# First LSTM's gates as three float32r products, with a remainder taken by VectorE

### Which function is being tuned?

```python
def gnn_lstm(x, adj, ...):                       # x: 128 graphs x 128 nodes x 128 features
    h = relu(adj @ (x @ Wg0 + bg0))
    h = relu(adj @ (h @ Wg1 + bg1))
    for p in 1, 2, 3, 4:                         # one LSTM for each window length p
        wins = h[:, :nw * p].reshape(B * nw, p, H)
        last = lstm_last(Wih[p-1], Whh[p-1], bih[p-1], bhh[p-1], wins)
        h[:, idx] = last                         # every p-th node is replaced
    return h
# LSTM step: i, f, g, o = split(x_t @ Wih.T + h @ Whh.T + b)
#            c = sigmoid(f) * c + sigmoid(i) * tanh(g);  h = sigmoid(o) * tanh(c)
# p = 1: one step from a zero state, so only x @ Wih[0].T counts, and gates i, g and o.
y = layernorm(x + gnn_lstm(x, adj, ...))
return layernorm(y + batchnormed_gnn(y, adj, ...))
```

### Which lines change?

The gates' f32 product becomes three float32r products that add up in one PSUM bank: rounded weights times rounded input, the weights' remainder times rounded input, rounded weights times the input's remainder. ScalarE's ReLU writes the rounded input (`h1_hi`); VectorE reads the same PSUM bank, takes the ReLU again and subtracts the rounded input (`h1_lo`). The front bank is free, and the gates start, only after that second reader. VectorE splits the weights `wih1` at the head of `prepare_back`. `h1_lo` lies over `h0T`, and several small tiles move or go to make room; the warm-up at the start becomes 8 f16 products of 512 columns in place of 24 float32r products of 200. VectorE's `lin0 biased` waits for the gates that read `h1_lo` in the half before. The scheduler gets the new operations, durations and waits, and a table `AHEAD_OP` of 93 offsets for single operations, so the orders on all engines differ.

```diff
@@ lstm_product
                 if p == 1:
                     if gate == "i":
-                        wait(pe, ("mix1", "out", k), g, h)
+                        wait(pe, ("mix1", "low", k), g, h)
                         if k == 0:
-                            pe.wait_ge(sem_loaded, 16 * LOADS)
+                            pe.wait_ge(sem_wih, 2)
...
-                    signal(mm(to[:], wih1_sb[:, GATES_FIRST.index(gate), :], h1T[:, k, :], start=True, stop=True),
-                           op, h)
+                    w = [t[:, GATES_FIRST.index(gate), :] for t in (wih1_hi, wih1_lo)]
+                    mm(to[:], w[0], h1_hi[:, k, :], start=True, stop=False)
+                    mm(to[:], w[1], h1_hi[:, k, :], start=False, stop=False)
+                    signal(mm(to[:], w[0], h1_lo[:, k, :], start=False, stop=True), op, h)
                     return
@@ front_product
-                        wait_earlier(pe, ("mix1", "out", 1 if alone else n), g, h, 1)
+                        wait_earlier(pe, ("mix1", "low", 1 if alone else n), g, h, 1)
...
-                            wait(pe, ("mix1", "out", 0), g, h)
+                            wait(pe, ("mix1", "low", 0), g, h)
@@ warm-up on TensorE
-            pe.wait_ge(sem_zeros, 2)
-            for _ in range(3 * WARM_UP):
-                mm(gate_bank[0][0][:, 0:200], zeros[:, 0:P], zeros[:], start=True, stop=True)
+            pe.wait_ge(sem_zeros, 1)
+            keep_warm(gate_bank[0][0], WARM_UP)
@@ VectorE
             def prepare_back():
 
+                ve.tensor_copy(wih1_hi[:], wih1_stage).then_inc(sem_wih, 1)
+                dve.wait_ge(sem_wih, 1)
+                ve.tensor_tensor(wih1_lo[:], wih1_stage, wih1_hi[:].bitcast(F32), ALU.subtract).then_inc(sem_wih, 1)
                 dve.wait_ge(sem_wr, 16)
...
+                elif op[1] == "low":
+                    n = op[2]
+                    wait(dve, ("mix1", "out", n), g, h)
+                    signal(ve.scalar_tensor_tensor(out=h1_lo[:, n, :].rearrange("p (t b) -> p t b", b=4),
+                                                   in0=front_to(g, h, n)[:].rearrange("p (b t) -> p t b", b=4),
+                                                   scalar=0.0, in1=h1_hi[:, n, :].bitcast(F32).rearrange("p (t b) -> p t b", b=4),
+                                                   op0=ALU.max, op1=ALU.subtract), op, h)
                 else:
                     stage, _, n = op
                     wait(dve, (stage, "product", n, 0 if stage == "lin0" else 3), g, h)
+                    if stage == "lin0":
+                        wait_earlier(dve, (LSTM_JOBS[n], "gate", "o"), g, h, 1)
@@ the scheduler
-    ("mix0", "product", 0, 0): (1, ("mix1", "out", 1)),
...
+    ("mix0", "product", 0, 0): ((1, ("mix1", "low", 1)), (5, ("back", "z", 3))),
...
+AHEAD_OP = {
+    ('PE', 'front', ('mix0', 'product', 0, 1)): 0.35,
...
+}
```

More of the change, by code:

```diff
@@ L1 @@
+import math
 from contextlib import ExitStack
@@ L9 @@
 F16 = mybir.dt.float16
+F32R = mybir.dt.float32r
 ALU = mybir.AluOpType
@@ L39, in matmul_us, with seen_us @@
     return passes * (columns / 2.4 + 2.5) / 1e3
-MIX_US = 2 * matmul_us(2 * P, 1)
+def seen_us(columns, passes):
+    return passes * (columns / 2.3 + 2.5) / 1e3
+MIX_US = 2 * matmul_us(2 * P + 7, 1)
 WIDE_US = 2 * matmul_us(2 * BANK, 1)
@@ L75, in front_stage @@
                        ("ACT", (stage, "out", n), scalar_us(BANK, 0) + (0.04 if stage == "lin0" else 0), after))
-            bank_free = (stage, "biased" if stage == "lin0" else "out", n)
+            if stage == "mix1":
+                ops.append(("DVE", (stage, "low", n), vector_us(BANK), [(stage, "out", n)]))
+            bank_free = (stage, {"lin0": "biased", "mix1": "low"}.get(stage, "out"), n)
     return ops
@@ L100, in lstm_stage @@
             for gate in gates:
-                after = [("mix1", "out", job[2])] if gate == "i" else []
+                after = [("mix1", "low", job[2])] if gate == "i" else []
                 after += [(prev, "act", gate)] if job[2] == 1 else []
-                ops.append(("PE", (job, "gate", gate), WIDE_US, after))
+                ops.append(("PE", (job, "gate", gate), matmul_us(BANK, 3), after))
         elif job[2] == 0:
             for gate in gates:
-                ops.append(("PE", (job, "gate", gate), matmul_us(n, 3), [(prev, "low")]))
+                ops.append(("PE", (job, "gate", gate), seen_us(n, 3), [(prev, "low")]))
         else:
             for gate in "igf":
-                ops.append(("PE", (job, "input", gate), matmul_us(n, 3), [(prev, "act", bank_reader(prev, gate))]))
+                ops.append(("PE", (job, "input", gate), seen_us(n, 3), [(prev, "act", bank_reader(prev, gate))]))
             for gate in "ig":
@@ L114, in lstm_stage @@
             ops.append(("PE", (job, "gate", "f"), matmul_us(n, 3), []))
-            ops.append(("PE", (job, "input", "o"), matmul_us(n, 3), [(job, "act", "i")]))
+            ops.append(("PE", (job, "input", "o"), seen_us(n, 3), [(job, "act", "i")]))
             ops.append(("PE", (job, "gate", "o"), matmul_us(n, 3), []))
@@ L174, in signal_of @@
         return "front_product"
+    if what == "low":
+        return "front_low"
     return "front_biased" if what == "biased" or op[0] == "lin1" else "front_out"
@@ L190 @@
 EARLIER = {
-    ("mix0", "product", 0, 0): (1, ("mix1", "out", 1)),
[L192 to L197, removed]
+    ("mix0", "product", 0, 0): ((1, ("mix1", "low", 1)), (5, ("back", "z", 3))),
+    ("mix1", "out", 0): ((1, (LSTM_JOBS[0], "gate", "o")),),
+    ("mix1", "out", 1): ((1, (LSTM_JOBS[1], "gate", "o")),),
+    ("lin0", "biased", 0): ((1, (LSTM_JOBS[0], "gate", "o")),),
+    ("lin0", "biased", 1): ((1, (LSTM_JOBS[1], "gate", "o")),),
+    (LSTM_JOBS[0], "gate", "i"): ((2, (LSTM_JOBS[-1], "act", "o")),),
+    (LSTM_JOBS[0], "act", "o"): ((2, (LSTM_JOBS[-1], "hidden")),),
+    (LSTM_JOBS[0], "high"): ((2, ("back", "tokens", 1, 1)),),
+    ("back", "tokens", 0, 0): ((1, ("back", "z_stats", 3)),),
 }
-SIGNAL_US = {"PE": {"ACT": 0.21, "DVE": 0.2}, "ACT": {"PE": 0.29, "DVE": 0.16},
+SIGNAL_US = {"PE": {"ACT": 0.21, "DVE": 0.2, "PE": 4.0}, "ACT": {"PE": 0.29, "DVE": 0.16},
              "DVE": {"PE": 0.18, "DVE": 0.13, "ACT": 0.13, "POOL": 0.16}, "POOL": {"DVE": 0.2}}
@@ L212 @@
 AHEAD_LAST = {("back", 3): 0.15, ("front", 1): 0.1, ("back", 1): -0.2, ("front", 0): -0.05, ("odd", 0): -0.05}
+AHEAD_OP = {
+    ('PE', 'front', ('mix0', 'product', 0, 1)): 0.35,
+    ('PE', 'front', ('mix0', 'product', 0, 3)): 0.05,
+    ('ACT', 'front', ('mix0', 'out', 1)): -1.25,
+    ('PE', 'front', ('lin0', 'product', 0, 0)): -0.7,
+    ('DVE', 'front', ('lin0', 'biased', 0)): -0.45,
+    ('ACT', 'front', ('lin0', 'out', 0)): -0.5,
+    ('PE', 'front', ('lin0', 'product', 1, 0)): -0.3,
+    ('PE', 'front', ('lin1', 'product', 0, 0)): -0.55,
+    ('PE', 'front', ('lin1', 'product', 1, 2)): 0.2,
+    ('DVE', 'front', ('mix1', 'low', 0)): -0.3,
+    ('PE', 'front', ('mix1', 'product', 1, 0)): -0.15,
+    ('PE', 'even', (('lstm', 1, 0), 'gate', 'i')): -0.5,
+    ('PE', 'even', (('lstm', 1, 0), 'gate', 'o')): 1.7,
+    ('DVE', 'even', (('lstm', 1, 0), 'high')): 0.45,
+    ('PE', 'even', (('lstm', 1, 1), 'gate', 'i')): -0.2,
+    ('PE', 'even', (('lstm', 1, 1), 'gate', 'g')): -0.6,
+    ('ACT', 'even', (('lstm', 1, 1), 'tanh')): -0.15,
+    ('DVE', 'even', (('lstm', 1, 1), 'high')): -0.1,
+    ('PE', 'even', (('lstm', 2, 0), 'gate', 'g')): -0.15,
+    ('DVE', 'even', (('lstm', 2, 0), 'new')): -0.1,
+    ('DVE', 'even', (('lstm', 2, 0), 'hidden')): -1.85,
+    ('DVE', 'even', (('lstm', 2, 0), 'low')): -0.85,
+    ('PE', 'even', (('lstm', 2, 1), 'high', 'g')): -0.25,
+    ('PE', 'even', (('lstm', 2, 1), 'input', 'o')): -0.6,
+    ('ACT', 'even', (('lstm', 2, 1), 'act', 'f')): -0.7,
+    ('ACT', 'even', (('lstm', 2, 1), 'act', 'o')): 0.4,
+    ('ACT', 'even', (('lstm', 3, 0), 'act', 'i')): -0.5,
+    ('DVE', 'even', (('lstm', 3, 0), 'high')): -0.05,
+    ('PE', 'even', (('lstm', 3, 1), 'input', 'g')): -0.7,
+    ('PE', 'even', (('lstm', 3, 1), 'high', 'i')): -0.95,
+    ('PE', 'even', (('lstm', 3, 1), 'gate', 'g')): -0.55,
+    ('DVE', 'even', (('lstm', 3, 1), 'cell')): 0.15,
+    ('ACT', 'even', (('lstm', 3, 1), 'tanh')): -0.4,
+    ('DVE', 'even', (('lstm', 3, 1), 'hidden')): 1.55,
+    ('DVE', 'even', (('lstm', 3, 1), 'low')): 1.95,
+    ('PE', 'even', (('lstm', 3, 2), 'high', 'i')): -0.2,
+    ('DVE', 'even', (('lstm', 4, 0), 'new')): -0.2,
+    ('DVE', 'even', (('lstm', 4, 0), 'low')): -0.2,
+    ('PE', 'even', (('lstm', 4, 1), 'input', 'f')): -0.25,
+    ('ACT', 'even', (('lstm', 4, 1), 'act', 'i')): -1.1,
+    ('PE', 'even', (('lstm', 4, 2), 'input', 'g')): -1.1,
+    ('PE', 'even', (('lstm', 4, 2), 'input', 'o')): -0.1,
+    ('PE', 'even', (('lstm', 4, 3), 'input', 'g')): -0.45,
+    ('ACT', 'even', (('lstm', 4, 3), 'act', 'i')): -0.85,
+    ('ACT', 'even', (('lstm', 4, 3), 'tanh')): -0.6,
+    ('PE', 'odd', (('lstm', 1, 0), 'gate', 'i')): -0.15,
```

(84 more changed lines are left out.)

### What does the profiler show before the change?

How to read it: one execution, slowest core, us unless ns; L and a number is a source line. 1 busy time by engine, 2 the same in 40 slices (tenths; PEclk the granted TensorE clock), 3 DMA queues, 4 the chain that set the end, 5 groups by cost and what they waited for, 6 DMA issues and landing times.

```text
span 849.5 us, 15294 instructions
## 1 busy us (share of the span) xinstructions
PE 813.4 (96%) x4872; PEld 518.7 (61%) x4872; DVE 704.7 (83%) x1795; ACT 592.9 (70%) x1186; POOL 68.0 (8%) x58
## 2 busy tenths in 40 slices
PE   9999999999999999999999999999999988999984
PEld 7666666666666666666666676666665654333442
DVE  5577979887988788878987898898889887577995
ACT  4577767776777677767776777677777752991488
POOL 0000000000000000000000000000000001000674
PEclk9999999999999999999999999999999989999998
DMA  5100010012001100110011001010010101244245
GB/s 194 46 26 1 21 55 1 27 49 76 2 26 49 74 0 25 49 70 4 25 49 54 20 25 50 26 51 25 26 50 5 47 25 51 87 136 147 76 155 192
DMA packets 17691, 44.94 MB, mean 53 GB/s; under 512 B 2032, under 2 KB 3184, under 8 KB 17520
## 3 DMA queue, kind: packets, MB, share of 16 engines
q1 hardware_dynamic: 17648, 44.39, 14.6%
HBM read 27.61 MB, written 16.78 MB: 52 GB/s over the span
## 4 chain that ended last, share of the span: by engine, by line
PE 75%; DVE 11%; issue 9%; ACT 4%; POOL 0%; ACTq 0%; DVEq 0%; POOLq 0%
PE gate_bank L731 15%; PE gate_bank L732 14%; PE gate_bank L716 8%; PE gate_bank L747 6%; PE gate_bank L757 6%; PE front_bank L643 3%; PE back_bank L689 3%; PE front_bank L654 3%; DVE bn L941 3%; PE front_bank L648 3%; PE front_bank L660 3%; PE gate_bank L740 3%; ACT z L859 2%; PE back_bank L697 1%; PE back_bank L699 1%
## 5 line engine op out<-in xcount | busy, mean ns | idle before, releaser
L731 PE MATMUL gate_bank<-h_hi,w_hi 128*128 128x256 f16 (+2 forms) x528 | 165.4, 313 | 5.9 <-DVE h_lo L1034 4.4
L809 ACT ACTIVATE gate_i<-gate_bank,lstm_bias 128x256 f32<-128x256 f32 (+2 forms) x176 | 100.0, 568 | 98.4 <-PE gate_bank L757 76.6
L732 PE MATMUL gate_bank<-h_hi,w_lo 128*128 128x256 f16 (+2 forms) x528 | 164.8, 312 | 0.0
L809 ACT ACTIVATE gate_o<-gate_bank,lstm_bias 128x512 f32<-128x512 f32 (+2 forms) x176 | 99.6, 569 | 31.7 <-PE gate_bank L757 22.6
L747 PE MATMUL gate_bank<-h_lo,w_hi 128*128 128x256 f16 (+2 forms) x384 | 117.6, 306 | 0.0
L731 PE MATMUL gate_bank<-s_hi,w_hi 128*128 128x256 f16 (+2 forms) x384 | 112.8, 302 | 2.2 <-DVE s_hi L1031 2.1
L732 PE MATMUL gate_bank<-s_hi,w_lo 128*128 128x256 f16 (+2 forms) x384 | 112.6, 302 | 0.0
L1018 DVE SCALAR_TENSOR_TENSOR gate_f<-gate_o,gate_f 128x512 f32<-128x512 f32 (+2 forms) x176 | 93.8, 539 | 20.0 <-ACT gate_f L815 17.8
L809 ACT ACTIVATE gate_g<-gate_bank,lstm_bias 128x256 f32<-128x256 f32 (+2 forms) x176 | 99.6, 566 | 4.4 <-PE gate_bank L740 2.0
L757 PE MATMUL gate_bank<-s_lo,w_hi 128*128 128x256 f16 (+2 forms) x384 | 100.4, 302 | 0.3 <-DVE s_lo L1034 0.3
L815 ACT ACTIVATE gate_f<-cell 128x512 f32<-128x512 f32 (+2 forms) x176 | 88.0, 507 | 9.3 <-DVE cell L1009 3.6
(11 more groups left out here) (162 smaller groups left out, 1571.6 us busy)
## 6 DMA issues: line engine op xcount, KB each, us to landing
x_front<-in_x SPq DMA_DIRECT2D x16, 512.0 KB, 4.1
rows_sb<-in_x SPq DMA_DIRECT2D x16, 512.0 KB, 3.3
x_kept<-normed_sb SPq DMA_DIRECT2D x16, 512.0 KB, 2.7
z<-x_kept SPq DMA_DIRECT2D x16, 512.0 KB, 3.7
out<-z SPq DMA_DIRECT2D x15, 512.0 KB, 3.1
z<-in_wr SPq DMA_DIRECT2D x1, 1536.0 KB, 6.4
out<-z SPq DMA_DIRECT2D x2, 256.0 KB, 2.2
wih_sb<-in_wih SPq DMA_DIRECT2D x1, 192.0 KB, 2.5
```

What stands on the lines that cost most here:

```text
L731: mm(dst, w[0], v[0], start=start, stop=False)
L732: mm(dst, w[1], v[0], start=False, stop=False)
L809: ins = activation(acts[gate][h][:, 0:n], gate_bank[h][bank_of(job, gate)][:, 0:n], ACT.Tanh if gate == "g" else ACT.Sigmoid, bias=lstm_bi ...
```

### How fast was the old version?

| | before |
|---|---|
| median of 3 runs | 850.24 us |
| profiled execution, own time | 851.29 us |
| span of its trace | 849.5 us |
| TensorE (PE) busy | 813.4 us, 96% |
| VectorE (DVE) busy | 704.7 us, 83% |
| ScalarE (ACT) busy | 592.9 us, 70% |
| granted TensorE clock, mean share of full speed | 0.987 |
| chain that ended last: PE, DVE, issue, ACT | 75%, 11%, 9%, 4% |

### Faster or slower?

New time over old: 0.9887, so faster.

The changed kernel takes 840.32 us (median of 4 runs, 840.05 to 841.75) against 850.06 us before (849.80 to 850.81): a ratio of 0.9887, with a 95% interval of 0.987 to 0.9905, so 9.7 us faster. The two profiled executions lie 10.8 us apart, because the one before took 1.2 us more than its median.

What follows compares the result with a forecast made beforehand. The prediction took TensorE to bound the kernel, as long as VectorE keeps up. Its terms summed as 850.2 - 18 + 7 + 3 = 842 us; it predicted 841 us, range 831 to 851.

Steps and rivals of the forecast that it cites:

- 18 for the gates: First LSTM on TensorE: three float32r products cut a gate from 0.86 to 0.64 us; 96 gates save 20.6 us, 18 counted.
- 7 for a wait at the start: At the start, TensorE waits until about 23 us for the first remainder, behind VectorE's weight splitting: 7 us lost.
- 3 for VectorE's new load: 32 remainders add 22 us to VectorE, 86% to about 91%; 3 us of new TensorE waits, new orders taking some back.
- What bounds the kernel: Between 64 and 340 us TensorE is busy 272.88 of 276 us; shortening its list counts while VectorE keeps up.
- The rival: Gates: at even half the warm-up's time per column, a gate takes 0.87 us, nothing saved, 860 us; slower given 0.17.
- The cold start: Old warm-up: 24 float32r products of 200 columns took 0.23 us each in the cold start, leaving the rate likely, unproven.
- Nothing later gives the start's loss back: After the start: the 7 us that TensorE loses waiting for the first remainder are not recovered later.

### Why was the prediction right, and which terms were not?

The main cause of the 9.7 us is the cheaper gate of the first LSTM on TensorE, the engine that is busy almost without a gap. A gate as one f32 product took 0.86 us; as three float32r passes of 0.23 us it takes 0.70 us. With one f32 product for a gate put back, and all orders, waits and VectorE's work left as they are, the kernel took 854.69 us in place of 840.32: 14.4 us for 96 gates. All the rest of the change together costs time: 854.69 us is 4.4 us over the 850.28 us of the kernel before on the same chip.

The forecast was 841 us. Its terms, 850.2 less 18 for the gates, plus 7 for a wait at the start, plus 3 for VectorE's new load, add up to 842; the last microsecond has no term. The time came out right and so did the mechanism of the gates. That it came so close was luck: the gates saved 3.6 us less than counted, the start cost about 1.5 us more, and TensorE's other waits, which were to grow by 3 us, shrank by 5.2 us.

- *What bounds the kernel: TensorE, as long as VectorE keeps up.* This was right. With the f32 gate put back, TensorE had the same 0.3 us unused from 64 to 340 us as in the changed kernel; the time followed the length of its list.
- *The gates save 20.6 us if a float32r pass streams like f16, and 18 us were counted.* The mechanism was right and the term too large. The pass takes 0.23 us in steady work against the 0.21 us of the f16 pass that was taken as its model, and 14.4 us are saved. The rival, that a pass takes as long for each column as the 200-column products of the old warm-up, or half as long (0.29 us for 512 columns), fell with the same 0.23 us. The cold start that the forecast named is at most part of why the warm-up was dear: at the lower clock level a pass of 512 columns took 0.43 us in the changed kernel, which by the same rate, an estimate, would be 0.17 us for 200 columns, against the 0.23 us seen there. What made up the rest was not tried.
- *The first remainder comes behind the one-time splitting of the weights on VectorE, 7 us lost.* This was right in its place and nearly in its size: TensorE waits 6.4 us, from about 15.0 to 21.4 us. What the term left out is the price of what follows: after the wait the granted clock's mean is 0.55 from 21 to 28 us, and the nine gate passes and sixteen front records there take 6.58 us, against 3.90 us for the same records in a run that does this splitting behind the first remainders. That is 2.7 us more that the forecast did not count. The forecast also missed a gain: the warm-up now ends at about 4.8 us and the first real product starts when its input lands, at 5.09 us instead of 6.63, so that the last product before the wait starts 1.2 us earlier (14.60 against 15.84).
- *Nothing later gives the start's loss back.* The runs bear this out up to about 650 us. With the splitting moved behind the first remainders the wait fell from 6.4 to 0.3 us, and TensorE was 8.9 us ahead at the end of the slow products. The moved work then made a new wait of 2.5 us and a slow stretch behind it, which left a lead of 5.1 us at 36 us; at 650 us it was still 5.1 us. The kernel took 836.33 us, 4.0 us less.
- *VectorE's load costs 3 us of new waits, with the new orders taking some back.* This step failed, and in its sign. Between 64 and 574 us TensorE's unused time fell from 5.6 us to 0.5 us. With the remainder taken of 8 columns in place of 512 the kernel took 838.70 us, so the added work costs about 1.6 us by the medians, at the edge of the scatter. What the forecast took for a side effect, the planning of the orders, is a condition of the whole gain: with its 93 offsets left out, and nothing else changed, the kernel took 878.56 us, and TensorE was unused for 20.4 of the same 510 us. The same cheap gates were then slower than the kernel before by 28 us. The gate's saving shows in the time only with orders fitted to the new work. That run doesn't show what the cheap gates would have made of the orders of the kernel before, since its scheduler knows the durations and waits of the change.

The traces' own account agrees. The end of the merged stages comes 14.3 us earlier with the cheap gates than with f32 ones (706.12 against 720.37). Against this stand 6.4 us of wait, 2.7 us at the lower clock and 0.6 us for a second short wait on `h0T` at 32 us; the earlier start gives back 1.2 us, and all other waits until the merged stages end give 5.2 us (13.8 before, 8.6 after). Together that is 11.0 us less, and the end of the merged stages moved by 10.84 us, from 716.96 to 706.12. What stays open is which offsets carry the planning, and what the kernel before would gain from orders planned in this way.

### What carries over to other kernels?

Where one engine has no gaps, price a change by the distance from start to start of its instructions, times their count; a swap of one f32 product for three float32r ones was worth 0.15 us each here. Then look for where the new dependence first bites, above all in the start, where one-time work stands in the same engine's order: here 6.4 us of wait brought 2.7 us of slower products at the lower clock with it. And count the static order as a part of such a change: the same instructions in orders not fitted to them cost 38 us.

### What did the runs show of the hardware?

- A float32r product of 512 columns starts 0.23 us after the one before, and its weights load in 0.19 us against 0.10 us for f16 (0.188 and 0.097 us). The Trainium skill's page "TensorE: Matmul & The Clock Gate" (section "Wait — 56ns, not 53.3ns?") gives 215.7 ns from start to start for 512 columns at the higher clock; f16 passes with `s_hi` agree with 0.21 to 0.22 us, f16 passes with `h_hi` take 0.22 to 0.23 us, and the float32r pass is the longest. Why it is longer was not tried.
- VectorE's busy time rose by only 12.7 us (704.7 to 717.4) for 32 remainders of 0.684 us, 21.9 us by their lengths. Back to back they start 0.60 us apart (the first two at 20.66 and 21.26 us): the recorded lengths overlap. The lengths of all VectorE records add up to 798.0 us before and 821.8 us after, so 11 us of what was added lie under other records, and the sum of lengths overstates what an added operation costs on a dense engine.
